# A DLRM tower on one core: 32 of 124 interaction tiles with the batch on the partitions, and half of the first layer's products between the tiles

**Profiler page.** How to read it: one execution, slowest core, us unless ns; L and a number is a source line. 1 busy time by engine, 2 the same in 40 slices (tenths; PEclk the granted TensorE clock), 3 DMA queues, 4 the chain that set the end, 5 groups by cost and what they waited for, 6 DMA issues and landing times.

```text
span 236.3 us, 3002 instructions
## 1 busy us (share of the span) xinstructions
PE 223.6 (95%) x1212; PEld 86.3 (37%) x1212; DVE 164.4 (70%) x181; ACT 35.8 (15%) x53; POOL 99.8 (42%) x108
## 2 busy tenths in 40 slices
PE   0799987999999999999999999999999999999995
PEld 0466532333333333333333333333332333333441
DVE  0899659487787887788788978787796777870000
ACT  2001350400310050000400002200000310000122
POOL 1777777777777777777777710000000000000000
PEclk9999999999999999999999999999999999999999
DMA  6999998111111111111111100000000000000000
GB/s 175 380 379 386 385 383 279 26 29 31 27 23 31 28 25 27 28 28 23 30 28 28 26 11 0 0 3 0 0 0 3 0 0 0 3 0 0 1 0 0
DMA packets 8933, 16.69 MB, mean 71 GB/s; under 512 B 2612, under 2 KB 3400, under 8 KB 8920
## 3 DMA queue, kind: packets, MB, share of 16 engines
q1 hardware_dynamic: 5304, 12.93, 15.2%
q0 software_dynamic: 3328, 3.41, 6.7%
q10 hardware_dynamic: 288, 0.17, 0.3%
HBM read 16.50 MB, written 0.00 MB: 70 GB/s over the span
## 4 chain that ended last, share of the span: by engine, by line
PE 81%; POOL 10%; DMA 4%; issue 3%; ACT 0%
PE u_ps L358 45%; PE z_ps L378 24%; POOL rows L230 10%; PE u_ps L386 6%; PE u_ps L420 3%; PE t_ps L343 3%; DMA rows<-in_tbl,idx 3%; DMA idx<-in_ids 2%; PE z_ps L375 0%; ACT h L280 0%; PE t_ps L428 0%; ACT y L283 0%
## 5 line engine op out<-in xcount | busy, mean ns | idle before, releaser
L320 DVE TENSOR_TENSOR prod<-u_ps,e_pair 128x1024 f32<-128x1024 f32 x112 | 129.9, 1217 | 33.0 <-PE u_ps L358 33.0
L358 PE MATMUL u_ps<-e_pair,w 64*128 64x512 f32 x496 | 115.4, 603 | 0.0
L230 POOL DMA_INDIRECT rows<-in_tbl,idx x104 | 99.6, 958 | 36.4 <-issue 31.4
L358 PEld LDWEIGHTS u_ps<-e_pair,w 64*128 64x128 f32 x496 | 44.9, 186 | 68.8 <-issue 42.9
L378 PE MATMUL z_ps<-prod,consts_sb 128*32 128x512 f32 x496 | 59.9, 599 | 0.0
L248 ACT COPY e_pair<-t_ps 128x512 f32<-128x512 f32 x14 | 8.2, 587 | 125.7 <-PE t_ps L343 121.8
L378 PEld LDWEIGHTS z_ps<-prod,consts_sb 128*32 128x32 f32 x496 | 12.8, 109 | 36.4 <-issue 18.4
L299 DVE TENSOR_SCALAR prod<-rows,consts_sb 128x512 f32<-128x512 int32 x48 | 20.5, 492 | 6.0 <-DMA consts_sb<-in_consts 6.0
L332 PE MATMUL u_ps<-prod,h 128*64 128x512 f32 x64 | 15.5, 635 | 7.5 <-DVE prod L299 7.5
L386 PE MATMUL u_ps<-z,w_sb 128*128 128x512 f32 x32 | 14.3, 599 | 0.0
L332 PEld LDWEIGHTS u_ps<-prod,h 128*64 128x64 f32 x64 | 9.2, 148 | 12.8 <-DMA h<-in_hot 7.4
(11 more groups left out here) (19 smaller groups left out, 20.2 us busy)
## 6 DMA issues: line engine op xcount, KB each, us to landing
w<-in_kp SPq DMA_DIRECT2D x14, 512.0 KB, 15.6
rows<-in_tbl,idx POOLq DMA_INDIRECT x104, 2.5
rows<-in_hot_ids SPq DMA_DIRECT2D x6, 256.0 KB, 5.9
h<-in_hot SPq DMA_DIRECT2D x3, 512.0 KB, 6.8
w_sb<-in_w SPq DMA_DIRECT2D x1, 1024.0 KB, 18.2
w<-in_kp SPq DMA_DIRECT2D x3, 256.0 KB, 9.7
w_sb<-in_w SPq DMA_DIRECT2D x1, 512.0 KB, 17.6
consts_sb<-in_consts ACTq DMA_DIRECT2D x1, 100.0 KB, 5.6
```

The costliest lines, as they stand in the source:

```text
L230: nc.gpsimd.indirect_dma_start(out=rows[:, k % ROW_SLOTS, t, c % 2, :], out_offset=None, in_=tables[order[c]], in_offset=bass.IndirectOffs ...
L320: nc.vector.tensor_tensor(made, have, e_pair[:, j:j + 1, :].broadcast_to([P, 2, B]), ALU.mult).then_inc(prod_done, 1)
L358: last = nc.tensor.matmul(u_ps[:, m % U_SLOTS, side, :], w[own, m, :], e_pair[own, c // 2, :], start=True, stop=True)
```

**Timings so far.**

| what | value |
|---|---|
| time, median of 3 runs | 238.63 us (238.43 to 238.98) |
| the profiled execution | 238.1 us, its span 236.3 us |
| TensorE matmul busy | 223.6 us (95%) |
| VectorE busy | 164.4 us (70%) |
| ScalarE busy | 35.8 us (15%) |
| GpSimd busy | 99.8 us (42%) |
| mean granted TensorE clock | 0.998 of full speed |

**Task.**

```python
# e: (512, 32, 64): one row of 64 from each of 32 embedding tables, by ids
row, col = np.triu_indices(32, k=1)                 # 496 pairs of fields
z = einsum('bni,oni,bno->bn', e[:, row], kernel, e[:, col])   # z[b,n] = e_row^T K_n e_col
h = concatenate([z, dense_ctx], axis=1)             # 512 x (496 + 16)
h = maximum(h @ W_top1 + b_top1, 0)                 # 512 wide
h = maximum(h @ W_top2 + b_top2, 0)                 # 256 wide
y = h @ W_top3                                      # 512 x 1
```

**Change tried.** Each of eight groups (a block k with a set of four earlier blocks) had four tiles, one for each earlier block; it now has four tiles, one for each 128 of the batch. In these 32 tiles the block is the stationary operand and the weights of four tiles move, so the batch lies on the partitions and the 64 elements of a pair on the free axis. VectorE multiplies with the gathered rows as they were before turning, which are kept. The sum of 64 is then done by ScalarE (21 tiles), GpSimd (10) or VectorE (1) into `z_rows_sb`, which TensorE turns once at the end. The other 92 tiles and their sums stay in three banks. Products lie in six slots for the one kind and four for the other. The first layer's products with the two full banks are made in `t_ps` behind tiles 87, 95, 105 and 112, copied by ScalarE to `h1`, and added by VectorE to the products with the other two banks.

```diff
+KEPT = [range(4, 8), range(8, 12)]
+KEPT_BLOCKS = [k for blocks in KEPT for k in blocks]
+KEPT_FIELDS = 8
+SUM_BY = {
+    (9, 0): ["act", "dve", "act", "act"],
+    (11, 0): ["act", "act", "act", "act"],
+    (12, 1): ["act", "act", "pool", "act"],
+    (13, 0): ["pool", "act", "act", "pool"],
+    (13, 1): ["pool", "act", "act", "pool"],
+    (14, 0): ["act", "pool", "act", "pool"],
+    (14, 1): ["act", "act", "pool", "act"],
+    (15, 1): ["act", "pool", "act", "pool"],
+}
+Z_AT = {group: 2 * KEPT_FIELDS * n for n, group in enumerate(SUM_BY)}
+PAD = {9: 3, 10: 1, 11: 2, 12: 2, 13: 2, 15: 5}
...
+def block_tiles(k):
+    sets = [n for b, n in SUM_BY if b == k]
+    columns = [j for j in range(k // 2 * 2) if not any(j in KEPT[n] for n in sets)]
+    columns += ["cross"] * (k % 2) + ["last"] * (k % 4 == 3)
+    in_rows = [("rows", n, t) for n in sets for t in range(BT)]
+    tiles = list(columns)
+    for n, tile in reversed(list(enumerate(in_rows))):
+        tiles.insert(n * len(columns) // (len(in_rows) + PAD.get(k, 0)), tile)
+    return tiles
...
+C_SLOTS = 6
+R_SLOTS = 4
+U_SLOTS = 3
...
-assert 2 * NU + DENSE == BANKS * P
+assert 2 * NU + DENSE == COLUMN_BANKS * P
+assert len(SUM_BY) * 2 * KEPT_FIELDS == P
...
+        stop = FIRST_UNIT[max(m - BEHIND, 0)] // GROUPS * GROUPS
+        if stop - at >= 2 * BURST and m - last >= BURST or m == BURST - 1:
             edge = (at // BANK_UNITS + 1) * BANK_UNITS
-            at = max(at, min(stop, edge))
+            at, last = min(stop, edge), m
...
+LATE = 3
...
+TURNED_BEFORE = {7: 2, 8: 3, 9: 3, 10: 4, 11: 2, 12: 6, 13: 5, 14: 3, 15: 5}
 for _k in range(HOT_BLOCKS, NK):
-    _m = FIRST[_k] - 2 if _k in (7, 8) else FIRST[_k] // BURST * BURST - 1
+    _m = FIRST[_k] - TURNED_BEFORE[_k] if _k in TURNED_BEFORE else max([m for m in BURSTS if m < FIRST[_k]], default=-1)
...
+PARTS_AT = [87, 95, 105, 112]
+TURN_AT = NT - 1
+for _n, _m in enumerate(PARTS_AT):
+    PE_BETWEEN[_m].append(("part", _n))
+    ACT_AHEAD[_m + 1].append(("part", _n))
+PE_BETWEEN[TURN_AT].append(("turn_rows", 0))
+ACT_AHEAD[TURN_AT + 1].append(("row_bank", 0))
+for _m in ROWS_SUM:
+    if ROWS_SUM[_m] == "act":
+        ACT_AHEAD[min(_m + 1 + LATE, NT)].append(("rows", _m))
...
-        prod = sb("prod", [P, P_SLOTS, 2, B])
+        column_prod = sb("column_prod", [P, C_SLOTS, 2, B])
+        row_prod = sb("row_prod", [P, R_SLOTS, 2, B])
...
-        h1_ps, h2_ps = banks_ps[:, 0:4, :], banks_ps[:, 4:6, :]
+        assert (NT - 1) % U_SLOTS == 0
+        h1_ps, h2_ps = banks_ps[:, 2:6, :], banks_ps[:, 0:2, :]
...
+        def product(m):
+            if IN_ROWS[m]:
+                return row_prod[:, PLACE[m] % R_SLOTS, :, :]
+            return column_prod[:, PLACE[m] % C_SLOTS, :, :]
+        def slot_free(engine, m):
+            at = PLACE[m] - (R_SLOTS if IN_ROWS[m] else C_SLOTS)
+            if at >= 0:
+                old = OF_KIND[IN_ROWS[m]][at]
+                if IN_ROWS[old]:
+                    engine.wait_ge(rows_summed[ROWS_SUM[old]], ROWS_COUNT[old])
+                else:
+                    engine.wait_ge(summed, -(-FIRST_UNIT[old + 1] // GROUPS))
...
+            halves = 0
+            for m in ROWS_SUM:
+                if ROWS_SUM[m] == "pool":
+                    k, (_, n, t) = TILES[m]
+                    made = product(m).rearrange("p s (r d) -> p (s r) d", d=D)
+                    pool.wait_ge(prod_done, m + 1)
+                    for half in (32, 16, 8, 4, 2):
+                        nc.gpsimd.tensor_tensor(made[:, :, 0:half], made[:, :, 0:half], made[:, :, half:2 * half],
+                                                ALU.add).then_inc(pool_added, 1)
+                        halves += 1
+                        pool.wait_ge(pool_added, halves)
+                    sums = z_rows_sb[:, t, Z_AT[k, n]:Z_AT[k, n] + 2 * KEPT_FIELDS]
+                    nc.gpsimd.tensor_tensor(sums, made[:, :, 0], made[:, :, 1],
+                                            ALU.add).then_inc(rows_summed["pool"], 1)
...
+            def sum_rows(m):
+                k, (_, n, t) = TILES[m]
+                act.wait_ge(prod_done, m + 1)
+                for side in range(2):
+                    for r in range(KEPT_FIELDS):
+                        z_at = Z_AT[k, n] + side * KEPT_FIELDS + r
+                        mine = product(m)[:, side, r * D:(r + 1) * D]
+                        last = nc.scalar.activation(mine, mine, ACT.Identity,
+                                                    accum_out=z_rows_sb[:, t, z_at:z_at + 1])
+                last.then_inc(rows_summed["act"], 1)
...
+                    elif task == "part":
+                        act.wait_ge(part_acc, n + 1)
+                        nc.scalar.copy(h1[:, n, :], t_ps[:]).then_inc(part_out, 1)
+                    elif task == "row_bank":
+                        act.wait_ge(rows_turned, 1)
+                        nc.scalar.copy(z[:, BANKS - 1, :], t_ps[:]).then_inc(row_bank_out, 1)
...
-                nc.scalar.activation(h1[:, n, :], h1_ps[:, n, :], ACT.Relu,
+                act.wait_ge(h1_added, n + 1)
+                nc.scalar.activation(h1[:, n, :], h1[:, n, :], ACT.Relu,
...
+                slot_free(dve, m)
+                made, have = product(m), u_ps[:, m % U_SLOTS, :, :]
+                if IN_ROWS[m]:
+                    _, n, t = j
+                    mine = kept[:, n, t:t + 1, :, :].rearrange("p t r d -> p t (r d)").broadcast_to([P, 2, B])
+                    nc.vector.tensor_tensor(made, have, mine, ALU.mult).then_inc(prod_done, 1)
+                    if ROWS_SUM[m] == "dve":
+                        dve.wait_ge(prod_done, m + 1)
+                        nc.vector.tensor_reduce(z_rows_sb[:, t, Z_AT[k, n]:Z_AT[k, n] + 2 * KEPT_FIELDS],
+                                                made.rearrange("p s (r d) -> p (s r) d", d=D),
+                                                mybir.AxisListType.X, ALU.add).then_inc(rows_summed["dve"], 1)
...
+            dve.wait_ge(part_out, H1 // P)
+            for n in range(H1 // P):
+                dve.wait_ge(h1_acc, n + 1)
+                nc.vector.tensor_tensor(h1[:, n, :], h1_ps[:, n, :], h1[:, n, :], ALU.add).then_inc(h1_added, 1)
...
+                if IN_ROWS[m]:
+                    t = j[2]
+                    for side in range(2):
+                        own = slice(side * D, (side + 1) * D)
+                        last = nc.tensor.matmul(u_ps[:, m % U_SLOTS, side, :], e_pair[own, k, t * P:(t + 1) * P],
+                                                w[own, at:at + 4, :].rearrange("p m n -> p (m n)"),
+                                                start=True, stop=True)
...
+            def first_part(n):
+                pe.wait_ge(bank_out, COLUMN_BANKS - 1)
+                pe.wait_ge(mlp_in, 5 * 16)
+                t_ps_free("parts")
+                for q in range(COLUMN_BANKS - 1):
+                    last = nc.tensor.matmul(t_ps[:], w1_sb[:, q, n * P:(n + 1) * P], z[:, q, :],
+                                            start=q == 0, stop=q == COLUMN_BANKS - 2)
+                last.then_inc(part_acc, 1)
+            def turn_rows():
+                for engine, n in ROWS_LAST.items():
+                    pe.wait_ge(rows_summed[engine], n)
+                t_ps_free()
+                for t in range(BT):
+                    last = nc.tensor.transpose(t_ps[:, t * P:(t + 1) * P], z_rows_sb[:, t, :], ident_sb)
+                last.then_inc(rows_turned, 1)
+            def row_part(n):
+                nc.tensor.matmul(h1_ps[:, n, :], w1_sb[:, BANKS - 1, n * P:(n + 1) * P], z[:, BANKS - 1, :],
+                                 start=True, stop=False)
...
-            pe.wait_ge(mlp_in, 5 * 16)
-            pe.wait_ge(bank_out, BANKS - 1)
-            pe.wait_ge(prod_done, NT - 1)
-            early = [n for n in range(H1 // P) if n // 2 != (NT - 1) % U_SLOTS]
-            for n in early:
-                for q in range(BANKS - 1):
-                    h1_part(q, n)
-            sum_units(at, NU)
+            whole_groups = FIRST_UNIT[NT - 1] // GROUPS * GROUPS
+            sum_units(at, whole_groups)
+            pe.wait_ge(row_bank_out, 1)
+            for n in range(H1 // P - 1):
+                pe.wait_ge(prod_done, NT - 2 + n // 2)
+                row_part(n)
+            sum_units(whole_groups, NU)
+            row_part(H1 // P - 1)
+            pe.wait_ge(bank_out, COLUMN_BANKS)
             for n in range(H1 // P):
-                if n not in early:
-                    for q in range(BANKS - 1):
-                        h1_part(q, n)
-            pe.wait_ge(bank_out, BANKS)
-            for n in range(H1 // P):
-                h1_part(BANKS - 1, n).then_inc(h1_acc, 1)

```

More of the change, by code:

```diff
@@ L32, in tile_units @@
     return [(side, 2 * k + side, (2 * j, 2 * j + 1)) for side in range(2)]
[L35 to L47, removed]
 HOT_BLOCKS = 3
@@ L51 @@
 HC = 8
-ID_SLOTS = [0, 1, 2, 8, 9, 10]
+PIECES = [(k, j) for k in range(NK)
```

(176 more changed lines are left out.)

**After the run.** Faster: a run takes 5.2% less time than it did.

The changed kernel takes 225.88 us (median of 4 runs, 225.83 to 226.65) against 238.53 us before (4 runs beside them): ratio 0.9477, interval 0.9458 to 0.9495, so 12.65 us or 5.2% less. The prediction was 227.5 us with a range of 222.5 to 234.

The account below looks back on a forecast made before the run. The prediction took TensorE to set the pace of the tiles: 238.6 us - 15.5 (dropped sums) + 0.65 (transposes) + 0.7 (VectorE's added pass) + 3 (waits) = 227.5 us, range 222.5 to 234.

Parts of the forecast that it names:

- What bounds the stage: Tile stage, 100 to 215 us: TensorE sets the pace, busy without a gap, VectorE 49.02 of 60 and 41.69 of 55 us.
- the 64 sum products: Turned tiles on TensorE: 32 tiles drop 0.48 us of summing each, 15.5 us off, all on the path.
- The eight first-layer products that moved forward: From the end to between tiles: no gain while TensorE is full, but fills it where VectorE would set the pace.
- VectorE's added pass: Ahead of the ReLUs in the end's chain: paid once, an estimated 0.7 us.
- VectorE's 1.22 us a tile: Tile stage: VectorE's time per tile, named as what would set the pace where TensorE is not full.
- The new load on ScalarE: Turned tiles: 21 tiles of 16 small sums, under about 4.3 us a tile, 89 us in all.
- 0.36 us a sum: Strongest slower case: accumulating sums on ScalarE take 121 us, 134 with other work, and the kernel ends near 250 us.
- The 3 us of waits: Tile stage: 3 us charged for waits, with three engines near full and fewer slots.
- four more transposes: TensorE: one more set of four transposes comes in, adding 0.65 us.

**Why the prediction was right.**

- **What bounds the stage, and the main cause.** The forecast was that TensorE sets the pace of the tiles, so that the 64 sum products which 32 turned tiles no longer need come off the end time whole, 15.5 us. That is what happened, and it is the main cause of the 12.65 us: when 64 products of almost the same size (31 weight columns in place of 32, all zero) were given back to TensorE in the changed kernel and nothing else was touched, it took 240.03 us in place of 225.88. The removed products are worth 14.15 us, 0.221 us each; the six runs with them spread over 1.45 us. The forecast took 0.242 us each (59.9 us of busy time over 248 products). A group's busy time counts the overlap with its neighbours too: the 64 products given back are busy 15.6 us by themselves and raise TensorE's busy time by 14.2. So this term was right in kind and 1.35 us too large.
- **The eight first-layer products that moved forward.** The forecast said that the move gains nothing by itself while TensorE is full, but fills it where another engine would set the pace, and charged 0.7 us for VectorE's added pass, as paid in the chain of the end. In the kernel before, the move alone made it 239.53 us, 0.95 us slower, as TensorE was full and the 16 products, split, were busy 15.3 us in place of 14.3. In the changed kernel the move is worth 3.8 us: with the products back at the end it took 229.67 us. So the move did what the forecast said. The pass did not: from the start of the last four first-layer products to the end it takes 14.0 us with it and 14.1 without, as TensorE goes on to the second layer while VectorE adds. (Half of 1.22 is 0.61, not 0.7; a pass takes 0.69.) That 0.7 lies near the 0.95 measured is luck.
- **Who would set the pace there was named wrongly.** The forecast named VectorE's 1.22 us a tile. With the products at the end, VectorE waited 2.7 us for ScalarE's sums in the late tiles and never for GpSimd's, and with the sums of both cut down as well the kernel took 227.40 us. So 2.3 to 2.6 of the 3.8 us came from the sums, and the waits put them down to ScalarE's. The rest, 0.7 to 1.5 us by what it is set against, fits VectorE's pace (it was busy 23.50 of the 25 us from 160 us on in that run, 21.67 in the changed kernel), but no run isolates it.
- **The new load on ScalarE.** The forecast put 16 small sums at no more than 4.3 us a tile, from a copy of 128 elements, and feared 0.36 us a sum. A sum takes 0.241 us, and the read of its accumulator, 0.188 us in the rows, overlaps it and the next sum: 336 of them are busy for 80.3 us, 3.8 us a tile, where the forecast had 89 us. The bound held.
- **The 3 us of waits.** They did not come. With the sums of ScalarE and GpSimd cut to almost nothing the kernel took 226.37 us against 225.88, so it had been losing nothing to them; and the steps below leave nothing for waits of another kind. This term was 3 us too large, on the slow side, and the 15.5 us 1.35 too large, on the fast side. The two errors offset each other in part, which is luck; what is left, about 1.6 us, is what 227.5 stands above the measured time.
- **The sum as measured.** From 238.58 us (the kernel before, beside these runs), +0.95 for the move alone gives 239.53; turning the tiles with the sum products' time kept on TensorE gives 240.03, +0.50, where 0.65 us for four more transposes was forecast (they are busy 0.65 us in the trace; a step of 0.5 us is within the spread of these runs); dropping that time gives 225.88, -14.15. Forecast of the same steps: +0.7, +0.65, -15.5 and +3 of waits.

One reading deserves a note. The changed kernel shows TensorE busy in 60.00 of 60 and 42.00 of 42 us from 100 us on, and the kernel before in 60.00 of 60 and 55.00 of 55; with the eight first-layer products taken out of the changed kernel's stretch it is still busy 40.43 of the 42 us from 160 to 202 us, though 7.9 us of work had left and the tiles ended only 4.0 us earlier. Busy shares of matmuls therefore do not tell how much room there is. The Trainium skill, Perfetto Trace Analysis, Identifying the Most-Contended Engine, says that the busy share of matmuls is not a good measure of how close one is to the roofline, since pipelined instructions look smaller in the trace. These runs agree that the share misleads: 7.9 us out of a full stretch brought 4.0.

**What to carry to other kernels.**

When one engine sets the pace, look for the part of its work that is only a reduction, and give it to engines with idle time in the layout that suits them: here the transposed tile made the sum a free-axis sum, and 14.15 us left TensorE at no cost to the end time, though ScalarE had little slack left by then (24.08 of 25 us busy from 160 us on). Once that engine has been relieved, work of its own that can stand anywhere belongs among the stages where its helpers are slowest: the same move lost 0.95 us before and gained 3.8 us after. Price a removed group by giving it back rather than by its busy time, which was 1.35 us too much here. And before an added pass is charged to the end, look whether another engine works on meanwhile.

**What the runs showed of the hardware.**

- A ScalarE pass of 128x64 with an accumulated sum costs 0.241 us, and 16 in a row run at about 0.24 us each, with the 0.188 us accumulator reads overlapping them.
- GpSimd's six halving additions of 128x1024 took about 3.6 us a tile (3.34 us for the first five with the gaps between them, 0.21 us for the last), and VectorE's product stayed at 1217 ns while GpSimd worked 19.67 of 42 us. The Trainium skill, SBUF — State Buffer, Who interferes with whom, says that a VectorE instruction with at most one input in SBUF, outside the two-port modes, does not contend with GpSimd; the product reads one input from PSUM and one from SBUF, and the trace agrees.
- First-layer products in pairs between tiles showed 618 ns a record and 15.3 us in all with their other half, where the kernel before, with all 16 behind the tiles in two stretches, had 599 ns and 14.3 us.
